# Gated cross-attention with RMSNorm: the last row tile in two halves of 256 columns, and the sum of the tile ahead of it on VectorE

**Profiler page.** How to read it: one execution, slowest core, us unless ns; L and a number is a source line. 1 busy time by engine, 2 the same in 40 slices (tenths; PEclk the granted TensorE clock), 3 DMA queues, 4 the chain that set the end, 5 groups by cost and what they waited for, 6 DMA issues and landing times.

```text
span 158.7 us, 2285 instructions
## 1 busy us (share of the span) xinstructions
PE 150.0 (95%) x808; PEld 130.8 (82%) x808; DVE 95.8 (60%) x168; ACT 65.5 (41%) x139; POOL 46.9 (30%) x61
## 2 busy tenths in 40 slices
PE   7999999999999999999999999999999999999910
PEld 7888789889898988988889898989898989888800
DVE  0887999737767665673585637726565656345231
ACT  3787792524354344425515215415141424041320
POOL 1000008406636612360574004004031313132440
PEclk9999999999999999999999999999999999999995
DMA  4999999940336394534326343291354211201003
GB/s 149 384 414 407 415 399 394 411 189 2 103 121 210 107 354 169 163 99 183 122 89 205 127 163 99 79 331 48 137 179 150 66 64 53 90 0 66 0 0 132
DMA packets 11098, 27.27 MB, mean 172 GB/s; under 512 B 1232, under 2 KB 2256, under 8 KB 11088
## 3 DMA queue, kind: packets, MB, share of 16 engines
q1 hardware_dynamic: 10800, 26.68, 47.1%
q10 hardware_dynamic: 288, 0.46, 0.8%
HBM read 23.46 MB, written 3.67 MB: 171 GB/s over the span
## 4 chain that ended last, share of the span: by engine, by line
PE 94%; DVE 2%; POOL 1%; ACT 0%; POOLq 0%; issue 0%; ACTq 0%; DVEq 0%
PE p_aT L308 13%; PE p_logit L327 8%; PE p_logit L323 8%; PE p_logit L324 8%; PE p_logit L222 4%; PE p_ctx L223 4%; PE p_ctx L224 4%; PE p_ctx L222 4%; PE p_logit L224 4%; PE p_logit L223 4%; PE p_scores L282 3%; PE p_scores L289 3%; PE p_scores L284 3%; PE p_q L222 3%; PE p_q L223 3%; PE p_q L224 3%
## 5 line engine op out<-in xcount | busy, mean ns | idle before, releaser
L650 POOL TENSOR_TENSOR wg<-wg 128x512 f32<-128x512 f32 x14 | 17.8, 1274 | 52.2 <-DVE wg L559 52.2
L644 POOL TENSOR_TENSOR x_lo<-x_raw,x_hi 128x448 fp32r<-128x448 f32 x12 | 18.2, 1538 | 34.8 <-ACT x_hi L399 34.8
L444 ACT ACTIVATE wg<-wg 128x512 f32<-128x512 f32 x14 | 8.8, 632 | 40.8 <-DVE wg L554 40.8
L308 PE MATMUL p_aT<-wq,mem_n 128*128 128x112 f32 x192 | 24.0, 275 | 0.0
L323 PE MATMUL p_logit<-wg_hi,x_hi 128*128 128x512 f32 x56 | 23.3, 416 | 0.0
L308 PEld LDWEIGHTS p_aT<-wq,mem_n 128*128 128x128 f32 x192 | 22.8, 192 | 0.1
L324 PE MATMUL p_logit<-wg_hi,x_lo 128*128 128x512 f32 x56 | 22.0, 392 | 0.0
L505 DVE TENSOR_TENSOR mem_t_lo<-mem_t,mem_t_hi 128x752 fp32r<-128x752 f32 x16 | 15.0, 940 | 9.6 <-ACT mem_t_hi L399 9.6
L417 ACT ACTIVATE probs<-p_scores,neg_max 112x375 f32<-112x375 f32 x16 | 9.2, 573 | 24.0 <-DVE neg_max L531 24.0
L565 DVE SCALAR_TENSOR_TENSOR wg<-wg,rstd,bw 128x512 f32<-128x512 f32 x14 | 14.1, 1005 | 5.0 <-POOL rstd L657 3.5
L327 PE MATMUL p_logit<-wg_lo,x_hi 128*128 128x512 f32 x56 | 15.9, 394 | 0.1
(11 more groups left out here) (79 smaller groups left out, 283.4 us busy)
## 6 DMA issues: line engine op xcount, KB each, us to landing
mem_n<-memN SPq DMA_DIRECT2D x16, 384.0 KB, 4.2
mem_t<-memT SPq DMA_DIRECT2D x16, 376.0 KB, 4.6
wg<-xN SPq DMA_DIRECT2D x14, 256.0 KB, 2.7
out<-wg SPq DMA_DIRECT2D x14, 256.0 KB, 2.0
x_raw<-xT SPq DMA_DIRECT2D x3, 896.0 KB, 10.4
wg<-w_gateT SPq DMA_DIRECT2D x4, 512.0 KB, 6.8
wq<-w_mem SPq DMA_DIRECT2D x4, 128.0 KB, 3.7
wc<-w_memT SPq DMA_DIRECT2D x1, 512.0 KB, 9.9
```

Source lines behind the costliest of these rows:

```text
L308: mm = pe.matmul(p_aT[:, e * N:(e + 1) * N], mem_n[:, b % GROUP, t * E + e * P:t * E + (e + 1) * P], probsT[:, b % 2, t * N:(t + 1) * N], ...
L644: nc.gpsimd.tensor_tensor(x_lo[:, k, cols], x_raw[:, g % 2, k], f32(x_hi[:, k, cols]), ALU.subtract).then_inc(xs_lo_ok, 1)
L650: nc.gpsimd.tensor_tensor(x_nat[:, t % XN], x_nat[:, t % XN], gated[:, t % 2], ALU.add).then_inc(fused, 1)
```

**Old kernel.**

| | before |
|---|---|
| median of 3 runs | 161.18 us (160.54 to 161.5) |
| profiled execution: its own time, its span | 160.46 us, 158.7 us |
| PE busy in the span | 95% (150.0 us) |
| DVE, ACT, POOL busy | 60%, 41%, 30% |
| granted TensorE clock, mean of the profiled run | 0.988 |
| last store issued, end of span | 155.83 us, 158.7 us |
| store of a tile (256 KB), from issue to landing, min/median/max | 2.0/2.0/3.9 us |

**Computes.**

```python
memory_proj = einsum('bme,de->bmd', memory, W_mem)
attn = softmax(einsum('bnd,bmd->bnm', x, memory_proj) / sqrt(512))
memory_context = einsum('bnm,bmd->bnd', attn, memory_proj)
gate = sigmoid(concat([x, memory_context]) @ W_gate.T + b_gate)
fused = x + gate * memory_context
out = fused * rsqrt(mean(fused ** 2, axis=-1) + 1e-6) * norm_w
```

**Change tried.** Tile 13 is worked on in halves of 256 columns from its bias to its stores: TensorE makes its context in columns 0 to 255 first (into the bank `p_ctx[1]`) and then 256 to 511 (into `p_ctx[0]`); VectorE makes bias, gate, sum and the product with the norm's weight of each half; ScalarE makes tanh and square of each half; GpSimd adds the two row sums. The last multiplication by the root is made by VectorE for the left half, stored from SyncE's queue, and by ScalarE for the right half, stored from ScalarE's queue. The sum of tile 12 is made by VectorE in place of GpSimd, and the output of tile 12 is made in its turn in the loop, ahead of the bias of tile 13.

```diff
@@ sync
-            store(T - 1)
+            sp.wait_ge(left_made, 1)
+            sp.dma_start(out[LAST, :, halves[0]], x_nat[:, LAST % XN, halves[0]]).then_inc(stored_left, 16)
...
@@ tensor
+            def last_context():
+                cols = slice(P * LAST % RING, P * LAST % RING + P)
+                pe.wait_ge(gated_made, LAST)
+                for h, half in enumerate(halves):
+                    for e in range(KE):
+                        mm = three(last_ctx[h][:, half], aT_hi[:, e, cols], aT_lo[:, e, cols],
+                                   wc_hi[:, e, half], wc_lo[:, e, half], e == 0, e == KE - 1)
+                    mm.then_inc(ctx_half, 1)
...
@@ scalar
+            def last_tanh(h):
+                act.wait_ge(logit_half_ok, h + 1)
+                nc.scalar.activation(gated[:, LAST % 2, halves[h]], gated[:, LAST % 2, halves[h]], ACT.Tanh, scale=0.5)\
+                    .then_inc(tanh_half, 1)
+
+            def last_square(h):
+                act.wait_ge(fused_half, h + 1)
+                nc.scalar.activation(gated[:, LAST % 2, halves[h]], x_nat[:, LAST % XN, halves[h]], ACT.Square,
+                                     accum_out=sq_half[:, h:h + 1]).then_inc(sq_half_made, 1)
...
-            square(T - 1)
+            last_square(0)
+            last_square(1)
+            act.wait_ge(scaled_half, 2)
+            act.wait_ge(rstd_made, T)
+            nc.scalar.activation(x_nat[:, LAST % XN, halves[1]], last_scaled[:, halves[1]], ACT.Copy,
+                                 scale=rstd[:, LAST:T]).then_inc(right_made, 1)
+            act.wait_ge(right_made, 1)
+            act.dma_start(out[LAST, :, halves[1]], x_nat[:, LAST % XN, halves[1]]).then_inc(stored_right, 16)
+            act.wait_ge(stored_right, 16)
@@ vector
+            def last_bias(h):
+                if h == 0:
+                    dve.wait_ge(logit_made, T)
+                    dve.wait_ge(sq_made, LAST - 1)
+                nc.vector.tensor_tensor(gated[:, LAST % 2, halves[h]], p_logit[LAST % 2][:, halves[h]],
+                                        bw[:, 0, halves[h]], ALU.add).then_inc(logit_half_ok, 1)
+            def last_gate(h):
+                dve.wait_ge(tanh_half, h + 1)
+                dve.wait_ge(ctx_half, h + 1)
...
+            def last_fuse(h):
+                dve.wait_ge(ld_xn[LAST % XN], 16 * (LAST // XN + 1))
+                dve.wait_ge(gated_half, h + 1)
...
+            def last_scale(h):
+                dve.wait_ge(fused_half, h + 1)
+                dve.wait_ge(sq_made, LAST)
+                nc.vector.tensor_tensor(last_scaled[:, halves[h]], x_nat[:, LAST % XN, halves[h]],
+                                        bw[:, 1, halves[h]], ALU.mult).then_inc(scaled_half, 1)
...
                 if gated_last is not None:
                     gate_context(gated_last)
+                if b == B:
+                    fuse(gated_last)
...
-                if gated_last is not None and b < B:
+                if gated_last is not None:
                     output(gated_last)
...
-                if before is not None:
+                if before == LAST:
+                    last_bias(0)
+                    last_bias(1)
+                elif before is not None:
                     add_bias(before)
...
-            gate_context(T - 1)
-            dve.wait_ge(fused, T)
-            output(T - 2)
-            output(T - 1)
+            for h in (0, 1):
+                last_gate(h)
+                last_fuse(h)
+            last_scale(0)
+            last_scale(1)
+            dve.wait_ge(scaled_half, 1)
+            dve.wait_ge(rstd_made, T)
+            nc.vector.tensor_scalar(x_nat[:, LAST % XN, halves[0]], last_scaled[:, halves[0]], rstd[:, LAST:T], None,
+                                    ALU.mult).then_inc(left_made, 1)
@@ gpsimd
                 if gated_last is not None:
-                    fuse(gated_last)
+                    if b < B:
+                        fuse(gated_last)
                     root(gated_last)
...
-            fuse(T - 1)
-            root(T - 1)
+            pool.wait_ge(sq_half_made, 1)
+            nc.gpsimd.tensor_scalar(mean_left[:, :], sq_half[:, 0:1], 1.0 / D, EPS, ALU.mult, ALU.add)\
+                .then_inc(sum_made, 1)
...
+            nc.gpsimd.tensor_scalar(mean[:, LAST:T], sq_half[:, 1:2], 1.0 / D, mean_left[:, 0:1], ALU.mult, ALU.add)\
+                .then_inc(mean_made, 1)
+            pool.wait_ge(mean_made, T)
+            nc.gpsimd.tensor_tensor(rstd[:, LAST:T], mean[:, LAST:T], neg_half[:, :], ALU.pow).then_inc(rstd_made, 1)
```

More of the change, by code:

```diff
@@ L27 @@
 WARM_UP = 8
+LAST = T - 1
+HALF = D // 2
 QUERIES_OF = {2: 1, 6: 2, 8: 3}
@@ L95, in build @@
         sq_sum = sb("sq_sum", [P, T])
+        sq_half = sb("sq_half", [P, 2])
+        mean_left = sb("mean_left", [P, 1])
         mean = sb("mean", [P, T])
@@ L145, in ring @@
             return slice(N * b % RING, N * b % RING + N)
+        logit_half_ok, tanh_half, ctx_half, gated_half, fused_half, scaled_half, sq_half_made, sum_made = (
+            sem(n) for n in ("logit_half_ok", "tanh_half", "ctx_half", "gated_half", "fused_half", "scaled_half",
+                             "sq_half_made", "sum_made"))
+        left_made, right_made, stored_left, stored_right = (
+            sem(n) for n in ("left_made", "right_made", "stored_left", "stored_right"))
+        halves = (slice(0, HALF), slice(HALF, D))
+        last_ctx = (p_ctx[LAST % 2], p_ctx[1 - LAST % 2])
+        last_scaled = gated[:, 1 - LAST % 2]
         block = ctx.enter_context(nc.Block())
@@ L214, in _ @@
                         load_rows(gated_last + XN)
-            store(T - 1)
+            sp.wait_ge(left_made, 1)
+            sp.dma_start(out[LAST, :, halves[0]], x_nat[:, LAST % XN, halves[0]]).then_inc(stored_left, 16)
             for s in range(XN):
-                sp.wait_ge(stored[s], 16 * len(range(s, T, XN)))
+                sp.wait_ge(stored[s], 16 * len(range(s, LAST, XN)))
+            sp.wait_ge(stored_left, 16)
         @block.tensor
@@ L391, in _ @@
                 if before is not None:
-                    context(before)
+                    if before < LAST:
+                        context(before)
+                    else:
+                        last_context()
                 if b == 8:
@@ L492, in _ @@
                     high_q(QUERIES_OF[b], 0, p_q)
-                if before is not None:
+                if before == LAST:
+                    last_tanh(0)
+                    last_tanh(1)
+                elif before is not None:
                     tanh(before)
@@ L561, in gate_context, with fuse @@
                     .then_inc(gated_made, 1)
+            def fuse(t):
+                dve.wait_ge(ld_xn[t % XN], 16 * (t // XN + 1))
+                dve.wait_ge(gated_made, t + 1)
+                nc.vector.tensor_tensor(x_nat[:, t % XN], x_nat[:, t % XN], gated[:, t % 2], ALU.add).then_inc(fused, 1)
             def output(t):
@@ L566, in output @@
                                                in1=bw[:, 1], op0=ALU.mult, op1=ALU.mult).then_inc(out_made, 1)
+            def last_bias(h):
[7 more added lines that the diff above has]
+                dve.wait_ge(ctx_half, h + 1)
+                nc.vector.scalar_tensor_tensor(out=gated[:, LAST % 2, halves[h]], in0=gated[:, LAST % 2, halves[h]],
+                                               scalar=1.0, in1=last_ctx[h][:, halves[h]], op0=ALU.add,
+                                               op1=ALU.mult).then_inc(gated_half, 1)
+            def last_fuse(h):
+                dve.wait_ge(ld_xn[LAST % XN], 16 * (LAST // XN + 1))
+                dve.wait_ge(gated_half, h + 1)
+                nc.vector.tensor_tensor(x_nat[:, LAST % XN, halves[h]], x_nat[:, LAST % XN, halves[h]],
+                                        gated[:, LAST % 2, halves[h]], ALU.add).then_inc(fused_half, 1)
+            def last_scale(h):
[3 more added lines that the diff above has]
+                                        bw[:, 1, halves[h]], ALU.mult).then_inc(scaled_half, 1)
             nc.vector.memset(warm[:, :], 1.0 / D).then_inc(warm_ok, 1)
@@ L666, in _ @@
                     low_x(g, k)
-            fuse(T - 1)
-            root(T - 1)
+            pool.wait_ge(sq_half_made, 1)
+            nc.gpsimd.tensor_scalar(mean_left[:, :], sq_half[:, 0:1], 1.0 / D, EPS, ALU.mult, ALU.add)\
+                .then_inc(sum_made, 1)
+            pool.wait_ge(sum_made, 1)
+            pool.wait_ge(sq_half_made, 2)
+            nc.gpsimd.tensor_scalar(mean[:, LAST:T], sq_half[:, 1:2], 1.0 / D, mean_left[:, 0:1], ALU.mult, ALU.add)\
+                .then_inc(mean_made, 1)
+            pool.wait_ge(mean_made, T)
+            nc.gpsimd.tensor_tensor(rstd[:, LAST:T], mean[:, LAST:T], neg_half[:, :], ALU.pow).then_inc(rstd_made, 1)
 _INS = ["x", "ctx_1024", "L0_xattn_W_mem", "L0_xattn_W_gate", "L0_xattn_b_gate", "L0_xattn_norm_w"]
```

**Effect.** New time over old: 0.989, so faster.

The changed kernel took 159.24 us (median of 4; 159.06 to 159.61) against 161.34 us before (median of 4; 160.54 to 161.66). The ratio on record is 0.989 with a 95% interval of 0.986 to 0.992; the two medians alone give 0.987. The profiled execution took 159.38 us with a span of 157.3 us, 1.4 us less than the span before.

A forecast was written before the change was run, and what follows sets the result against it. TensorE bounds the kernel to its last matmul near 151.2 us; then tile 13's serial tail counts, its steps ending at 154.36 against 155.80, 1.4 us earlier. Forecast 159.8 us, 0.9% faster, between 158.9 and 160.6.

The forecast's parts named there:

- the last result: End of tile 13's output: forecast at 154.36 us, against 155.80 before, or 1.4 us earlier.
- From the bias to the root: Tile 13's tail: bias from 149.80 us, half operations 0.42 to 0.43 each, right row sum, mean and root 1.03, handoffs 0.15.
- The right half of the context: TensorE's last matmul output for tile 13: there at 151.2 us, before its gate at about 151.6.
- The last multiplication: Last step of tile 13's output, after the root: 0.42 us.
- The stores: Tile 13's halved stores: land in the whole one's time or slightly less; ScalarE waits perhaps 0.1 us before issuing.
- Tile 12: Ahead of the tail: root about half a microsecond sooner, output ends at about 149.8 us, delaying tile 13's bias 0.0 to 0.2.
- The way to miss that the forecast named: Tile 12's output delays the bias some 0.4 us and ScalarE's store lands 0.8 us later than SyncE's: 161.0 us, no change.

**Why the prediction came out right, and which of its steps did not.**

The forecast was 159.8 us, 1.4 us less than the 161.18 us then known for the kernel before. Measured were 159.24 us against 161.34, which is 2.1 us less, while the span of the profiled executions fell by 1.4 us. That the forecast met the fall of the span to a tenth is luck in part: the last result came 0.59 us later than forecast, and the end of the program followed it 0.55 us sooner. The medians fell by 0.8 us more than the part that was changed, which became 1.3 us shorter. The timed executions were not traced, so where that lies is not shown; most likely it is the first microseconds of the program, which scatter. The four timed executions of the changed kernel have spans of 157.3 to 157.5 us, near that of the profiled one with its early start, but those of the same kernel with one whole store, which starts in the same way, have 157.7 to 158.8.

**The main cause.** About half of the gain comes from VectorE making the sum of the last tile (13) in place of GpSimd: 0.69 us against 1.27 for 128x512. With that sum moved at full width and no halves (and tile 12 as in the change), the time fell to 0.993 of before, and the part from the first context matmul of tile 13 to the end of the span fell by 0.72 us, out of 1.31 for the whole change. Two half stores from two queues in place of a whole one gave 0.32 us. The halves themselves gave only 0.16 us ahead of the last result, and 0.17 came off the end of the program, behind the last bytes, for a reason not found (0.72 + 0.32 + 0.16 + 0.17 = 1.37, less the 0.06 by which tile 12's part alone made the stretch longer).

**From the bias to the root: nearly right.** The forecast priced each half operation of VectorE and ScalarE at 0.42 to 0.43 us and left 1.03 us from the right square to the root, 4.14 us in all with its handoffs. It took 4.34 us (149.71 to 154.05): the half operations came out at 0.42 us as priced, the step from the right square to the root at 1.16, and the handoffs at about 0.25 in place of the 0.15 allowed. The right half of the context did arrive before its gate. The Trainium skill, "VectorE: DVE Perf Modes", section on the TRN2 errata, gives (N+151)/0.96 ns for an fp32 `tensor_tensor` add, which makes an estimate of 424 ns at 256 columns, and says that many small tiles pay a fixed latency each where one large tile pays it once. The trace agrees, with 0.42 us at 256 columns and 0.69 at 512.

By the trace two operations of 256 columns take 0.15 us more than one of 512. That is a large part of why the halves bring so little: gate and sum of both halves take 1.81 us, from 150.62 to 152.43, where gate and sum of the whole tile, both on VectorE, took 1.48. The halves do gain where two engines work side by side: the first gate starts 0.91 us after the bias in place of 1.47, since it waits for half a tanh and half the context only. The last multiplication gains nothing by them, as the next paragraph shows.

**The last multiplication: wrong.** The forecast allowed 0.42 us for it, on two engines at once. From the root to the last result it took 0.90 us (154.05 to 154.95): ScalarE, released by the same root as VectorE, began 0.28 us after it and needed 0.51 us where VectorE needed 0.35. From the first start to the last end that is 0.79 us, no less than the 0.75 us of one multiplication of the whole tile on VectorE. With both halves multiplied by VectorE, one behind the other, the last result came 0.72 us after the root, and counted from the bias it came 0.18 us sooner (one execution). So the last result came 0.85 us sooner than before and not 1.44.

A part of ScalarE's length goes with the scale taken from SBUF: its squares and its copies of 256 columns, with a fixed scale, took 0.416 and 0.419 us, this multiplication 0.508. The Trainium skill, "ScalarE: Activation LUTs", section on what ACT_TABLE_LOAD costs, says that each such operand adds about 93 ns. The trace agrees, with 89 to 92 ns. The late start is not of that kind: the exponentials, which take their bias from SBUF, begin 0.03 us after the maximum that releases them.

**The stores: wrong, in the other direction.** The forecast had the halved stores land in the time of the whole one or slightly less. From the last result to the end of the span it was 2.35 us in place of 2.90. With one whole store, issued when both halves were done, it was 2.68. The left half is issued 0.44 us before the right one and moves first, and only about 0.5 us of movement belongs to the right half in place of 0.8. So the pair of half stores, with its second queue, is worth 0.33 us of the 0.55; which share the second queue has was not tried. The rest is not explained. Having SyncE wait for the last tile's buffer slot last, in the kernel before, left the stretch at 2.85 us, so it is not that order.

**Tile 12: right.** The forecast had the root of tile 12 about half a microsecond sooner (it was 0.71, at 148.86 in place of 149.57), and its output out of the way just as the logits are ready. The output ended at 149.64 and the bias began at 149.71, 0.20 us after the first context matmul, exactly as before. The room is small: with tile 12's sum left on GpSimd and all else changed, the bias began 0.48 us later against that matmul, and the part from there to the end of the span was 0.36 us longer. Done alone, tile 12's part changes nothing (0.999 of the time before). It is a condition of the gain and no source of it. That its store no longer comes near the last one is worth nothing either: with tile 12's part alone it took 2.88 us from the last result to the end.

**The way to miss that the forecast named: neither half of it came.** It feared a bias 0.4 us late and a store from ScalarE's queue that lands 0.8 us later than one from SyncE's. The bias was not late, and ScalarE's store landed 1.8 us after its issue, SyncE's 1.9.

**What to carry to other kernels.**

In a serial tail, first ask which engine makes each step. Here one step of 512 columns moved from GpSimd to VectorE was worth 0.72 us, and all that the cutting into halves brought, its two stores and the unexplained part at the end with it, was 0.65. Halves gain where two engines can overlap on them (0.56 us from bias to gate) and lose where two steps stand on one engine (0.33 us in gate and sum), since two operations of half the width take longer than one. The heads of two executions differed by up to 1.2 us here; read from one instruction near the change to the end of the span, parts of 0.3 us could still be told apart. Where the last step is to be shared by two engines, read the start and the length of that step on each, with the operand it will use; halving the last store paid here, where the first half was issued 0.44 us before the second.

**What the runs showed of the hardware that was not expected.**

- The last multiplication on ScalarE began 0.39 us after the end of the root that released it, VectorE's 0.11. In the two other traces where both engines share that step the gap between them was the same (0.27 and 0.29 us, here 0.28). The cause of this late start is not known.
- GpSimd took 1.27 us for a sum of 128x512, VectorE 0.69, a factor of 1.8. The Trainium skill, "GPSIMD Engine Reference", section 3.1 on elementwise work, gives 1.96 for an fp32 sum of 2048 columns; at 512 columns it is somewhat less here.
- Stores of 256 KB and 128 KB both began to move 0.8 us after their issue. The whole one landed after 2.0 to 2.1 us, the halves after 1.8 to 1.9.

The head of the program scatters by more than a microsecond. In the trace with one whole store the first products of the queries ran at half the pace, and all behind them came later; its timeline:

```profile
5.17 0.57 PE L251 MATMUL p_aT<-x_hi,wq_hi 128*128 128x448 f32 x1
5.54 0.57 PE L255 MATMUL p_q<-x_hi,wq_lo 128*128 128x448 f32 x1
...
7.16 0.36 PE L251 MATMUL p_aT<-x_hi,wq_hi 128*128 128x448 f32 x1
7.36 0.37 PE L255 MATMUL p_q<-x_hi,wq_lo 128*128 128x448 f32 x1
```

They follow each other every 0.37 us at 5.2 and every 0.20 us at 7.2, while the granted clock is recorded as 1.00, the level of 2.4 GHz, in both stretches. In the trace of the changed kernel they go every 0.20 us from 4.9 us on, so this trace lost about 1.1 us (7.16 against 6.10 us for the eighth of these products) ahead of all that the change touches. Of the eight traces, before and changed alike, three have the slow pace for about six products, two for one or two, and three not at all. Why one execution starts at the slower pace and another does not was not tried.
